# Blocks share the right one-hot table of their border tile, and read their bounds one block ahead

## What was changed

The tile at a border, the last of block b and the first of block b + 1, has the same sources for both. The right table of a block's last tile is now used once more, as that of the next block's first tile; of this tile only the left table is made anew. A third column of the table in SBUF holds the number of that shared tile; where the two blocks share none, it is the number of an empty tile (170), whose left table is zero. In the first column lo moves one on where a tile is shared. Last right tables have four places (slot 3 of both buffers, then slot 0 of both), so that each outlives its own block. VectorE loads the bounds of block b + 1 before the back tiles of block b, into a second set of registers. The products, their number and their order stay as they were, except in block 0, which has one front tile fewer and one middle tile more.

```diff
...
 BANDS = D // WIN + WIDE
+NARROW = BANDS - WIDE
 CHUNKS = 10
...
             iota_h = sb(nc, scratch, "iota_h", [128, BLOCKS * WIN], F16)
-            table = sb(nc, scratch, "table", [1, BANDS, 2], I32)
+            table = sb(nc, scratch, "table", [1, BANDS, 3], I32)
+            meeting = sb(nc, scratch, "meeting", [1, 4, NARROW - 1])
             left = [sb(nc, scratch, "left", [P, HOTS, 128], BF16),
...
         LOADS, LATER, EARLY = 14, 3, 4
-        NARROW = BANDS - WIDE
...
-            eng.load(registers, table[0:1, bass.ds(b, 1), :])
-            return (eng.snap(registers[0], min_val=0, max_val=ET - ENDS - 1),
-                    eng.snap(registers[1], min_val=ENDS + 1, max_val=ET))
+            read_range(eng, registers, b)
+            return range_in(eng, registers)
+
+        def read_range(eng, registers, b):
+            eng.load(registers, table[0:1, bass.ds(b, 1), 0:len(registers)])
+
+        def range_in(eng, registers):
+            limits = ((0, ET - ENDS), (ENDS + 1, ET), (0, ET))
+            return [eng.snap(r, min_val=low, max_val=high) for r, (low, high) in zip(registers, limits)]
+
+        def last_table(turn):
+
+            return turn % 2, slice(3, 4) if turn < 2 else slice(0, 1)
...
             dve.memset(zeros[:, :], 0.0).then_inc(coef_ready, 1)
-            dve.memset(record[:, ET, 0:2], -1.0)
+            dve.memset(record[:, ET, :], -1.0)
             dve.memset(coef[:, 0:ET, 3], 1.0).then_inc(coef_ready, 1)
...
             dve.wait_ge(bounds_turned, 2)
-            dve.tensor_copy(table[:, :, :].rearrange("a b k -> a k b"),
+            dve.tensor_copy(table[:, :, 0:2].rearrange("a b k -> a k b"),
                             TP[1][0:1, 0:2 * BANDS].rearrange("a (k b) -> a k b", k=2)).then_inc(table_ready, 1)
...
-            bounds = [dve.alloc_register(n) for n in ("made_lo", "made_hi")]
+            bounds = [[dve.alloc_register(n + parity) for n in ("made_lo", "made_hi", "made_shared")]
+                      for parity in ("_even", "_odd")]
             made = dve.alloc_register("middles_made")
...
-            def one_hots(b, odd, slot, t):
-
-
-                dve.scalar_tensor_tensor(
+            def shared_tables():
+
+                now, apart, same, index = (meeting[:, k, :] for k in range(4))
+                link(dve.tensor_copy(now, TP[1][0:1, 1:NARROW]))
+                link(dve.tensor_tensor(apart, TP[1][0:1, BANDS:BANDS + NARROW - 1], now, ALU.subtract))
+                link(dve.tensor_scalar(same, apart, 1.0, None, ALU.is_equal))
+                dve.tensor_tensor(table[:, 1:NARROW, 0], now, same, ALU.add)
+                link(dve.scalar_tensor_tensor(index, now, float(-ET), same, ALU.add, ALU.mult))
+                dve.tensor_scalar(table[:, 1:NARROW, 2], index, float(ET), None, ALU.add).then_inc(table_ready, 1)
+                dve.wait_ge(table_ready, 2)
+
+            def left_hots(b, odd, slot, t):
+
+
+                return dve.scalar_tensor_tensor(
                     left[odd][:, slot, :].rearrange("p a (k d) -> p (a k) d", k=4),
...
                     ALU.is_equal, ALU.mult)
+
+            def one_hots(b, odd, slot, t):
+                left_hots(b, odd, slot, t)
                 return right_hots(odd, slot, t)
...
-            def one_hots_of(b, odd):
-                lo, hi = block_range(dve, bounds, b)
+            def one_hots_of(b, turn):
+                odd = turn % 2
+                first = isinstance(b, int) and b == 0
+                lo, hi, *shared = block_range(dve, bounds[0][0:2], 0) if first else range_in(dve, bounds[odd])
                 dve.wait_ge(front_free, b + 1)
-                one_hots(b, odd, slice(0, 1), lo)
-                one_hots(b, odd, slice(1, 2), lo + 1).then_inc(front_ready, 1)
-                with dve.Fori(lo + 2, hi - 2) as t:
+                if not first:
+                    left_hots(b, odd, slice(0, 1), shared[0])
+                one_hots(b, odd, slice(1, 2), lo).then_inc(front_ready, 1)
+                with dve.Fori(lo + 1, hi - 2) as t:
                     n = dve.snap(made, min_val=0, max_val=BANDS * ET)
...
                     dve.reg_add(made, made, 1)
+
+                if not (isinstance(b, int) and b in (0, NARROW - 1)):
+                    read_range(dve, bounds[1 - odd], b + 1)
                 dve.wait_ge(back_free, b + 1)
                 one_hots(b, odd, slice(2, 3), hi - 2)
-                one_hots(b, odd, slice(3, 4), hi - 1).then_inc(back_ready, 1)
+                left_hots(b, odd, slice(3, 4), hi - 1)
+                right_hots(*last_table(turn), hi - 1).then_inc(back_ready, 1)
...
                 n = dve.snap(made, min_val=0, max_val=BANDS * ET)
-                dve.wait_ge(front_free, NARROW + 1)
+                dve.wait_ge(front_free, NARROW + 2)
                 dve.wait_ge(back_free, NARROW + 1)
...
                 first = WIN * NARROW + 128 * (b - NARROW)
-                lo, hi = block_range(dve, bounds, b)
+                lo, hi = block_range(dve, bounds[0][0:2], b)
                 with dve.Fori(lo, hi, 2) as t:
...
             for b in range(5):
-                one_hots_of(b, b % 2)
+                one_hots_of(b, b % 4)
+                if b == 0:
+                    shared_tables()
+                    read_range(dve, bounds[1], 1)
             with dve.Fori(0, WCH // 2 - 1) as g:
...
                     for k in range(4):
-                        one_hots_of(8 * g + 4 * par + 5 + k, (5 + k) % 2)
+                        one_hots_of(8 * g + 4 * par + 5 + k, (5 + k) % 4)
                     low_weights(g, par)
...
             norm(first_step, 0, 1, lambda s: tile_of(X, s))
-            one_hots_of(NARROW - 2, 0)
+            one_hots_of(NARROW - 2, 2)
             applied(0, 1)
-            one_hots_of(NARROW - 1, 1)
+            one_hots_of(NARROW - 1, 3)
             ring_is_free()
...
-            def products(out, odd, slot, start=False, stop=False):
+            def products(out, odd, slot, start=False, stop=False, shared=None):
                 lhs = left[odd][:, slot, :].rearrange("p a d -> p (a d)")
+                table_of, there = (odd, slot) if shared is None else shared
                 for at in range(0, N, 512):
...
                     ins = pe.matmul(out[:, at:at + size], lhs,
-                                    right[odd][:, slot, at:at + size].rearrange("p a d -> p (a d)"),
+                                    right[table_of][:, there, at:at + size].rearrange("p a d -> p (a d)"),
                                     start=start, stop=stop)
...
-            def build(b, bank):
+            def build(b, turn):
+                bank = turn % 2
                 out = B[bank]
...
                 pe.wait_ge(front_ready, b + 1)
-                products(out, bank, slice(0, 1), start=True)
-                products(out, bank, slice(1, 2)).then_inc(front_free, 1)
+                first = isinstance(b, int) and b == 0
+                if not first:
+                    products(out, bank, slice(0, 1), start=True, shared=last_table((turn - 1) % 4))
+                products(out, bank, slice(1, 2), start=first).then_inc(front_free, 1)
                 pe.matmul(out[:, bass.ds(WIN * b, WIN)], eye[0:WIN, 0:128], eye[0:WIN, 96:96 + WIN], start=False, stop=False)
-                with pe.Fori(lo + 2, hi - 2):
+                with pe.Fori(lo + 1, hi - 2):
                     n = pe.snap(used, min_val=0, max_val=BANDS * ET)
...
                 products(out, bank, slice(2, 3))
-                products(out, bank, slice(3, 4), stop=True).then_inc(back_free, 1)
+                products(out, bank, slice(3, 4), stop=True, shared=last_table(turn)).then_inc(back_free, 1)
...
             for k in range(4):
-                build(k, k % 2)
+                if k == 1:
+                    pe.wait_ge(table_ready, 2)
+                build(k, k)
             with pe.Fori(0, WCH // 2 - 1) as g:
...
                     for k in range(4):
-                        build(8 * g + 4 * par + 4 + k, k % 2)
+                        build(8 * g + 4 * par + 4 + k, k)
                         if k > 0:
...
             for k in range(4):
-                build(NARROW - 4 + k, k % 2)
+                build(NARROW - 4 + k, k)
                 if k > 0:
```

## The program it belongs to

```python
# 21250 edges, sorted by dst: 20000 random ones (each both ways) and 1250 self-loops
row, col = edge_index[0], edge_index[1]                       # src, dst
W = zeros((1024, 1024)).at[row, col].add(nnz_weight)          # first graph layer: a weight from the edge list
x = x + layernorm(x) @ W.T + bias
...
deg = segment_sum(ones_like(dst), dst, 1250)                  # second graph layer
norm = rsqrt(deg)[src] * rsqrt(deg)[dst]
out = segment_sum((h @ W2)[src] * norm[:, None], dst, 1250) + b
```

## Where the time went without the edit

| what | value |
|---|---|
| time, median of 3 runs | 876.09 us (875.19 to 876.11) |
| the profiled execution: its own time / its span | 876.8 us / 874.9 us |
| mean granted clock of TensorE | 0.956 of full speed |
| busy over the span: PE, DVE, ACT, POOL | 770.4, 601.5, 314.2, 181.2 us |
| right tables (L518), narrow and wide | 139 + 64, 543 ns each as recorded |
| left tables of narrow blocks (L509) | 345 ns each as recorded |
| one-hot tables of a tile on DVE: recorded starts apart, left to left | 0.72 us |
| ACT's copies of narrow blocks, from / to in the span | 21.7 / 167.2 us |
| a block's three copies on ACT, from first start to last end | 3.5 us |
| copies of a block by ACT: L1115, L1119, L1122 | 1.21, 1.02, 1.02 us, 32 of each |

### One profiled run, no edit

How to read it: one execution, slowest core, us unless ns; L and a number is a source line. 1 busy time by engine, 2 the same in 40 slices (tenths; PEclk the granted TensorE clock), 3 DMA queues, 4 the chain that set the end, 5 groups by cost and what they waited for, 6 DMA issues and landing times. The chain is left out here.

```text
span 874.9 us, 13241 instructions
## 1 busy us (share of the span) xinstructions
PE 770.4 (88%) x4007; PEld 579.8 (66%) x4008; DVE 601.5 (69%) x1197; ACT 314.2 (36%) x496; POOL 181.2 (21%) x185
## 2 busy tenths in 40 slices
PE   3887787889899999999997999999999489998396
PEld 1443343457676777867674878887777389898275
DVE  8998989863457668484665641466999755948664
ACT  0999798331223212122146636320000132234210
POOL 0244334304322303230210101001444100310000
PEclk9999999899999999999976999999999889999699
DMA  1455554453300000000120005030000002000032
GB/s 39 86 82 103 115 110 68 64 139 86 126 1 1 0 0 0 0 0 1 49 98 0 1 1 216 1 145 1 0 0 0 1 1 73 1 1 2 3 118 114
DMA packets 24168, 40.42 MB, mean 46 GB/s; under 512 B 7532, under 2 KB 14281, under 8 KB 24127
## 3 DMA queue, kind: packets, MB, share of 16 engines
q1 hardware_dynamic: 19105, 26.17, 8.9%
q0 software_dynamic: 3072, 8.39, 7.0%
q10 hardware_dynamic: 1950, 5.33, 1.9%
HBM read 23.18 MB, written 8.33 MB: 36 GB/s over the span
## 5 line engine op out<-in xcount | busy, mean ns | idle before, releaser
L847 PE MATMUL B<-right,left 125*128 (+2 forms) x417 | 92.9, 360 | 21.3 <-DVE right L518 16.0
L394 POOL DMA_DIRECT2D totals<-block_out x64 | 57.0, 1065 | 115.6 <-DMA totals<-block_out 64.1
L847 PEld LDWEIGHTS B<-right,left 125*128 (+1 forms) x417 | 37.8, 101 | 59.9 <-issue 27.2
L518 DVE TENSOR_SCALAR right<-iota_h,record 125x1250 f16 (+1 forms) x139 | 75.5, 543 | 0.0
L611 DVE TENSOR_TENSOR X<-Y,X 125x512 f32 (+1 forms) x20 | 13.8, 691 | 77.0 <-PE Y L940 75.9
L940 PE MATMUL Y<-WT_high,xT_high 128*125 128x512 f32 x160 | 65.9, 412 | 0.0
L940 PE MATMUL Y<-WT_low,xT_high 128*125 128x512 f32 x160 | 63.1, 394 | 0.0
L940 PE MATMUL Y<-WT_high,xT_low 128*125 128x512 f32 x160 | 62.9, 393 | 0.0
L366 POOL TENSOR_TENSOR rstd<-veps,mhalf 125x2 f32<-125x2 f32 x20 | 19.7, 987 | 203.0 <-DVE veps L581 202.9
L847 PE MATMUL B<-right_odd,left_odd 125*128 125x512 bf16 (+1 forms) x192 | 41.5, 353 | 12.4 <-ACT block_out L1122 6.7
L1115 ACT ACTIVATE counts<-B 32x1250 f32<-32x1250 f32 x32 | 38.6, 1207 | 15.9 <-PE B L871 10.6
(11 more groups left out here) (287 smaller groups left out, 2006.3 us busy)
## 6 DMA issues: line engine op xcount, KB each, us to landing
totals<-block_out POOLq DMA_DIRECT2D x64, 128.0 KB, 4.1
out<-X SPq DMA_DIRECT2D x20, 250.0 KB
w1raw<-in_L_gnn_W SPq DMA_DIRECT2D x4, 1024.0 KB, 8.8
ct_dram<-ct_stage ACTq DMA_DIRECT2D x10, 312.5 KB
X<-in_x SPq DMA_DIRECT2D x6, 500.0 KB
X<-in_x ACTq DMA_DIRECT2D x4, 500.0 KB
CT<-ct_dram SPq DMA_DIRECT2D x2, 937.5 KB
GU<-in_L_ffn_w_gate SPq DMA_DIRECT2D x1, 1536.0 KB, 6.4
```

The source lines that it names most:

```text
L394: pool.dma_start(totals[lanes, par], block_out[32 * part - 32:32 * part, q], accum_op=ALU.add).then_inc(added_up[par][q], 16)
L518: return dve.tensor_scalar(right[odd][:, slot, :].rearrange("p a d -> p (a d)"), iota_h[0:P, 0:N], record[:, bass.ds(t, 1), 1:2].rearrange ...
L847: ins = pe.matmul(out[:, at:at + size], lhs, right[odd][:, slot, at:at + size].rearrange("p a d -> p (a d)"), start=start, stop=stop)
```

## Forecast, written ahead of the run

VectorE, busiest in the building stage, could give about 18 us, but ScalarE's copies cap the gain at 13; accumulating DMAs and TensorE's gaps eat some, leaving 7: 876.1 - 7 = 869.0 us, 8 times in 10 between 863.0 and 875.0.

## Measured

Run time went up by 0.81%.

| | before | after |
|---|---|---|
| time, median | 875.64 us (875.05 to 876.11, 4 runs) | 882.35 us (880.55 to 883.44, 4 runs) |
| ratio | | 1.0081 (1.0059 to 1.0104) |
| the profiled execution: time / span | 876.8 / 874.9 us | 883.44 / 881.6 us |
| right tables made by VectorE, narrow and wide blocks together: buffer `right` + buffer `right_odd` | 139 + 64 | 124 + 48 |
| VectorE busy between 20 and 180 us | 145.33 us | 133.34 us |

A second measurement of the change, beside 17 runs of the kernel before, gave 881.6 us for 873.98: 1.0095 (1.0065 to 1.0125).

The account below looks back on a forecast made before the run.

Parts of the forecast that it names:

- Work saved on VectorE: Building stage, narrow blocks: about 30 right tables at 0.45 us go, 13.5 us of VectorE's time.
- That bounds read a block ahead would take away most of the gaps called issue: Building stage: most of VectorE's idle gaps before left one-hots go, 6.1 us before those of one buffer alone.
- Cost of the shared tile's number: VectorE, building stage: six small operations that make the new table add 1 to 2 us, once.
- ScalarE's floor: Building stage: ScalarE's copies need at least 132 us where they now take 145, so at most 13 us shows; 7 taken.
- The later stages start that much earlier and keep it: Behind the building stage: later stages start 7 us earlier and keep it, 876.1 - 7 = 869.
- The strongest way to the other side: ScalarE and accumulating DMAs hold the building pace, 1.5 us late start stays, TensorE's clock worsens: 878 us; slower had 0.05.

## Looking back

### Why the prediction was wrong

The prediction was 869.0 us, 7 us faster; the change was 6.7 us slower, 882.35 us for 875.64. The main cause of the loss is the third word in VectorE's register load. The change adds the number of the shared tile to the table from which each block's bounds are read, so a load has three words. With nothing else changed, a third, unused word made the kernel before 7.1 us slower (883.02 us for 875.9; ratio 1.0085, 1.006 to 1.0111), and the change with only two words to load was as fast as before (876.75 for 875.9; 1.0013, 0.9984 to 1.0043), where the change itself has 1.0081.

- **Work saved on VectorE: right.** The prediction took 30 right tables at 0.45 us, 13.5 us. The profile has 31 fewer (203 and 172), and VectorE's busy time between 20 and 180 us fell from 145.3 to 133.3 us.
- **That bounds read a block ahead would take away most of the gaps called issue: failed.** With the change the gaps before the left tables rose from 8.3 to 24.3 us. Reading ahead was not the reason: alone, it left the gaps at 8.0 us and the time where it was (0.9994), so it neither cost nor gained.
- **Cost of the shared tile's number: this is the step that failed and turned the sign.** The sum held 1 to 2 us, once, for the six small operations that make the new column, and nothing for reading it in every block. The prediction saw where the load stands and not how long it is. A load of two words took at least 0.52 us, one of three at least 0.74, and single ones of either kind over 2 us. In the profile of the change a load started at 57.7 us with one table left to work on, lasted 2.45 us, and the next table came at 60.45. The Trainium skill, Perfetto Trace Analysis, section Sequencer Loop, says that engine instructions are pushed into a queue while control instructions are executed by the sequencer itself. The trace agrees in that the load stands on the sequencer's row, and VectorE ran out of queued work and stood for 2.12 us. The Trainium skill, DMA: Bandwidth & Descriptors, section Latency and other measured facts, gives about 600 ns as the floor of a `tensor_load`; here it is 524 ns for two words and 740 for three, so the measurement decides. The small operations, which the sum did hold, show once and not for long: ScalarE's second block starts at 26.5 us for 25.1, its third at 30.0 for 29.9.
- **ScalarE's floor: right as a limit, but 7 us was taken from it too freely.** With 30 right tables simply left out of the kernel before, so that nothing is added, the time fell by 0.7 us (875.18 for 875.9; 0.9981, 0.9961 to 1.0001). That is the term's real size. TensorE waited 5.5 us for tables in place of 16.8, and 17.6 us for ScalarE's copies in place of 8.8. With the change on two words these waits are 7.1 and 17.8 us. ScalarE works 18.6 of 20 us in a typical stretch, VectorE 19.3, so most of what one gave up was waited for at the other. This reading is argued from the two rows; the second of them also stood at 16.2 us when the bounds were merely read ahead, at an unchanged time.
- **"The later stages start that much earlier and keep it": failed.** The profiles of the same two kernels left the building stage about 4 us early (VectorE's second norm, behind it, started at 192.1 and 192.4 us for 196.1), but their medians were 875.18 and 876.75 us, for 875.9. In the profile with the tables left out, TensorE's granted clock between 200 and 240 us was 0.91 of 2.4 GHz for 0.96, and the lead behind that stretch was 2.1 us; the clock between 738 and 800 us was 0.97 for 1.00, and the last matmul ended at 868.3 us as in the kernel before. In the profile on two words the clock was 0.91 too; the last matmul ended 1.9 us early, and the last stores took 6.1 us for 4.7. These are single executions: whether the clock takes the lead every time was not measured.
- **The strongest way to the other side** was given as 878 us, through the table's late start, 1.5 us, and a worse clock. The direction was the measured one, and a worse clock was indeed there: 0.91 between 200 and 240 us in the profile of the change, where its delay grew from 1.6 to 3.3 us. But neither makes the loss. The late start was made good to 0.2 us by the third block, and the same 0.91 stands in the two kernels that lost nothing, while the kernel before with the unused word lost 7.1 us with 0.96.
- **The size beyond the stage.** In its profile the change left the building stage 1.6 us late, and 2.4 us late when it was profiled again. The last matmul of the first profile came 2.4 us late (870.7 for 868.3), and then the last stores took 9.1 us for 4.7; that adds up to the 6.7 us between the two profiled spans. In the second profile the stores took 5.9 us with about the same median time, so a good part of the 9.1 can be chance; whether a part of it belongs to the change is open. The clean case is the kernel before with the unused third word: its profile left the stage 4.7 us late, and its last matmul ended 4.5 us late.

What stays open: why one word more costs VectorE more than its 0.22 us per load. Thirty times 0.22 is 6.5 us, and the gaps of the kernel before with the unused word grew by 6.0, which would fit; but the kernels that both share the table and load three words have gaps of 24 and 27 us. Part of it is that the loads grew by more than their floor: between 18 and 160 us they took 0.87 to 0.97 us on average in the four kernels with two words and 1.25 to 1.45 in the four with three. Some loads in every kernel take over 2 us, and no run isolated what they wait for.

### What to carry to other kernels

Where three engines stand within about a tenth of each other, as here, work taken from one of them can be worth almost nothing (14 us of tables, 0.7 us of time), while a stall added to it can be paid in full (6.0 us more gaps with the unused word, 7.1 us of time). So price first what a change adds to each turn of the loop, down to the words of a register load, and look at the queue's own rows, which the table of busy times leaves out. A value that can be had from registers already loaded (here the last block's hi less one, since all 31 borders share a tile) should not be loaded again.

### What the runs showed of the hardware that was not expected

A register load from SBUF on VectorE's queue has a floor that grows with its words: 524 or 525 ns for two and 740 or 741 for three in the narrow blocks of every kernel here. Its median there was 649 to 1177 ns and its longest 2.1 to 4.7 us, and no run tells the long ones from the short. With rows of three words in the table, TensorE's loads of two words kept a floor of 529 to 532 ns. One unused word more in the load of each of the 32 narrow blocks made a program of 876 us slower by 7.

The granted clock of TensorE between 200 and 240 us, behind the building stage, was 0.96 in the three profiled kernels that make every right table and 0.91 in the five profiles with fewer tables (the change twice, the sharing read at the block's start, the change on two words, the tables left out). What makes it so was not tried.
